# An attention and feed-forward block in 16 batches: operand stacks copied from SBUF to SBUF instead of by way of DRAM, another setup order, and the last batch's output product by halves

## The chip, the core and the metric

The kernel runs on one core of a Trainium2 chip. The metric is the device time of one execution in microseconds (us). The engines are named as in the profile: PE (matrix products and transposes; PEld is its weight load), DVE (vector), ACT (scalar, activations), POOL (GpSimd), SP (issues most DMAs; its queue is SPq). DMA engines move data between DRAM and SBUF, or within SBUF. PSUM has eight banks, named bank[0] to bank[7] in the code.

## The reference

For each of 16 batches with 128 tokens `x` (512 wide) and 128 context rows `ctx` (256 wide; the last 16 rows are the "dca" rows):

```python
xn = layernorm(x)
q = ln_head(xn @ Wq + bq)                      # 16 heads of 32
k, v = ctx[:112] @ Wk + bk, ctx[:112] @ Wv + bv; k = ln_head(k)
kd, vd = split(ctx[112:] @ Wkv_dca + bkv_dca);  kd = ln_head(kd)
att = softmax(q k^T / sqrt(32)) v + softmax(q kd^T / sqrt(32)) vd
x1 = x + att @ Wo + bo
f = layernorm(x1)                              # then an 8-bit FFN:
y = relu(fakequant(f) @ fakequant(kernel) + fakequant(bias))
out = x1 + fakequant(y)
```

`ln_head` normalises each head's 32 values and applies a gain and a shift. `fakequant` rounds to 127 steps of the row's (or column's) largest magnitude.

## The kernel before

**Stages.** Every engine has its own program. All of them call `step(L, A, N, Bt, C, D)` once for each t from -3 to 17. In a step each engine works on up to six batches at different stages: L = t+3 (load, layer norm of x), A = t+2 (transposes of x and ctx; k, q and v products), N = t+1 (head norm, high and low parts, stacks, first half of the scores), Bt = t (rest of the scores, softmax, weighing of values, transposed context), C = t-1 (output product, x1, second layer norm, FFN product), D = t-2 (quantised result). Batch 0 is A in step -2, N in step -1 and Bt in step 0. Step -1 is called the fill step below. Steps 1 to 13 have all six stages. In steps 14 to 17 the pipe drains: step 14 has N = 15, Bt = 14, C = 13, step 15 has Bt = 15 and C = 14, step 16 has C = 15, step 17 has D = 15.

**Order.** The order on each engine is the order in which `step` is written. Engines wait for one another through semaphores (`Signal`, `ParitySignal`), and each engine does its instructions strictly in its order. A helper's instruction carries the helper's line (L565 is ACT's `copy`, L1193 is every split product on PE).

**Split operands.** Products run on a high and a low part of each operand. `q_hi, q_lo, k_hi, k_lo` are [128, 4, 128] in fp16. For the scores PE reads `q_stack` and `k_stack` (two buffers each, by the parity of the batch), in which the 128 partitions hold four slots of 32 (slot, head dimension). The slots of `k_stack` are (k_hi, k_lo, k_hi, k_lo), those of `q_stack` (q_hi, q_hi, q_lo, q_lo). So one product over 128 partitions sums high and low terms. In each step SP fills the stacks by way of the DRAM tensor `stack_scratch`: four writes (L365, L367, L370, L372), each with the part twice, then, after waits for all writes of that stack, one read each of 512 KB (L376 for k, L379 for q). PE reads the stacks first in `scores(0)` and `scores(1)` of batch N (L1275), late in the step, after the FFN product of batch C (L1417) and ahead of the context transposes of batch Bt (L1430) and the v product of batch A:

```python
if N is not None:
    pe.wait_ge(*kstack_in.of(N))
    pe.wait_ge(*qstack_in.of(N))
    scores(0)
    scores(1)
```

The context transposes wait for POOL's `combine` (L489, the tile `finals`), which waits for DVE's `normalise` (L996, L1002), which waits for PE's `weigh` (L1306).

**Setup.** The weights are split, and constants are made, in the first steps. In step -2: on ACT `setup_squares`, `setup_selectors` (the tile `sel`, L565) and `setup_columns` (magnitudes of the FFN kernel, L611). In step -1: on PE `setup_dca(0)` and `(1)` (L1241), `setup_values` (L1227), `setup_ffn` (L1248 and L1254), and `setup_output` (L1262, the product that makes the output bias) behind `scores(1)`; on DVE `setup_squares` (L895), `setup_columns`, `setup_maxima`. In steps 0 and 1 on DVE: `low_output` (L850), `setup_ffn(0)` and `(1)` (L953, L954), `setup_output` (L937) and `setup_ffn_bias` (L942 to L946). `bias_split` and `ones3` are 128 partitions high, of which three hold something.

**Last batch.** Batch 15 is handled as all others: context transposes into bank[6] (L1430), copy to `cT_hi` on ACT, `cT_lo` on DVE (L1013), output product (L1193), x1 (L1091), layer norm and FFN steps that alternate between DVE, POOL (L457, L461, L528, L499, L521) and ACT (L762, L793, L787), and `finish` on DVE (L978), followed by the store.

## Time and profile before

| | |
|---|---|
| runs | 392.56 and 396.11 us, median 394.34 |
| the profiled execution's own time | 396.52 us |
| its span | 394.7 us |
| outside its span | 1.8 us |
| PE busy | 332.4 us (84%) |
| DVE busy | 313.4 us (79%) |
| ACT busy | 216.8 us (55%) |
| POOL busy | 180.0 us (46%) |
| DMA queue of SP | 55.17 MB, 42.3% of 16 engines' span |

The span is the time from the first to the last recorded instruction, and all starts below are counted from its start. Busy shares are averages over steps of different kinds. A matmul's end is modelled, so back-to-back products read as overlapping. In the rows of a timeline, the figure in brackets is how long the engine was idle just before, and behind the arrow stands what ended that. "issue" is time in which the engine waited for nothing that the profile shows, and a wait for a DMA's landing can stand there.

### The profile page before, as it was taken

Reading aid. Unit: us, or ns where it says so; the run is one execution under the profiler, and the core shown is the slowest. Engines: PE = TensorE matmul, PEld = TensorE weight load, DVE = VectorE, ACT = ScalarE, POOL = GpSimd, SP = SyncE. Lnnn points to the kernel's source line nnn. Section 1 sums busy time; section 2 is a strip of 40 time slices with the busy share of each in tenths; the row PEclk is TensorE's granted clock in tenths of the full one; section 3 lists DMA queues with packets and bytes.
Section 4 is the critical chain, followed back from the end, with each engine's and each line's share of the span. In section 5 each row is a group of like instructions: output and inputs, shape, how many; then the busy total and the mean of one; then the engine's idle time right before and its main releaser. Section 6 shows DMA issues by size and latency. Waiting matters only on the chain.

```text
span 394.7 us, 7650 instructions
## 1 busy us (share of the span) xinstructions
PE 332.4 (84%) x2383; PEld 264.1 (67%) x2383; DVE 313.4 (79%) x829; ACT 216.8 (55%) x396; POOL 180.0 (46%) x267
## 2 busy tenths in 40 slices
PE   1494968798999999999999999999999898869720
PEld 1353646687787878788778787878777777657500
DVE  4989745799889898989888989898979796965442
ACT  2276554455376657575747565757575656542311
POOL 7301321415363737382728383838272726252532
PEclk9998889999899999999999999999999999997965
DMA  8760452607153627181728181727271607260001
GB/s 274 223 246 1 144 194 80 199 13 247 30 179 106 233 80 265 47 273 39 229 83 271 46 296 40 266 69 258 70 240 49 224 28 243 72 199 2 27 27 53
DMA packets 40036, 55.92 MB, mean 142 GB/s; under 512 B 8249, under 2 KB 26941, under 8 KB 39997
## 3 DMA queue, kind: packets, MB, share of 16 engines
q1 hardware_dynamic: 39628, 55.17, 42.3%
q8 instruction: 19, 0.31, 0.4%
q10 hardware_dynamic: 368, 0.27, 0.3%
q14 instruction: 21, 0.16, 0.1%
HBM read 33.93 MB, written 21.50 MB: 140 GB/s over the span
## 4 chain that ended last, share of the span: by engine, by line
PE 61%; issue 12%; DVE 12%; POOL 6%; ACT 3%; SPq 3%; DMA 2%; DVEq 0%; POOLq 0%; ACTq 0%
PE bank L1193 28%; PE bank L1306 10%; PE bank L1275 3%; PE bank L1286 3%; PE bank L1287 2%; SPq L296 2%; PE bank L1417 2%; POOL finals L489 2%; PE bank L1430 2%; PE bank L1199 2%; PE bank L1350 1%; PE bank L1345 1%; DVE neg_max L989 1%; DMA bias_split<-bias_parts 1%; PE bank L1219 1%
## 5 line engine op out<-in xcount | busy, mean ns | idle before, releaser
L1306 PE MATMUL bank<-v_aug,prob_store 128*128 128x66 f32 x512 | 67.8, 276 | 4.2 <-DVE seg_out L1002 2.8
L470 POOL TENSOR_TENSOR k_lo<-wkv_raw,k_hi 128x448 f16<-128x448 f32 x16 | 16.7, 1041 | 118.0 <-issue 110.5
L1306 PEld LDWEIGHTS bank<-v_aug,prob_store 128*128 128x128 f32 x512 | 64.1, 194 | 5.8 <-issue 3.9
L676 ACT ACTIVATE prob_store<-bank,exp_scale 128x512 f32<-128x512 f32 x64 | 42.2, 685 | 25.0 <-PE bank L1287 24.5
L989 DVE TENSOR_REDUCE neg_max<-bank 128x4 f32<-128x448 f32 (+1 forms) x128 | 45.1, 415 | 11.0 <-PE bank L1275 10.9
L687 ACT ACTIVATE wkv_raw<-bank,affine 128x448 f32<-128x448 f32 (+1 forms) x32 | 22.4, 747 | 44.1 <-PE bank L1345 43.7
L489 POOL TENSOR_TENSOR finals<-seg_out 128x128 f32<-128x128 f32 x64 | 34.5, 547 | 14.3 <-DVE seg_out L1002 13.5
L1286 PE MATMUL bank<-q_stack,k_stack 128*128 128x128 f16 x256 | 33.9, 220 | 1.4 <-ACT maxT L565 1.4
L1287 PE MATMUL bank<-maxT,sel 128*128 128x128 bf16 x256 | 33.7, 219 | 0.0
L1286 PEld LDWEIGHTS bank<-q_stack,k_stack 128*128 128x128 f16 x256 | 26.4, 104 | 5.5 <-issue 3.8
L1275 PE MATMUL bank<-k_stack,q_stack 128*128 128x128 f16 x256 | 20.7, 226 | 10.7 <-issue 10.5
L1193 PE MATMUL bank<-wq_hi,xT_hi 128*128 128x512 f32 x64 | 29.7, 464 | 0.0
L1002 DVE TENSOR_TENSOR seg_out<-bank,rden 128x256 f32<-128x256 f32 x64 | 27.2, 424 | 2.9 <-POOL finals L489 0.6
L1193 PE MATMUL bank<-wo_hi,cT_hi 128*128 128x512 f32 x64 | 27.6, 431 | 1.7 <-DVE cT_lo L1013 1.7
L1275 PEld LDWEIGHTS bank<-k_stack,q_stack 128*128 128x128 f16 x256 | 17.1, 101 | 17.4 <-issue 15.2
L996 DVE RECIPROCAL rden<-bank 128x8 f32<-128x8 f32 x64 | 13.1, 204 | 18.4 <-PE bank L1306 18.1
L1193 PE MATMUL bank<-wo_lo,cT_hi 128*128 128x512 f32 x64 | 26.2, 410 | 0.0
L1193 PE MATMUL bank<-wo_hi,cT_lo 128*128 128x512 f32 x64 | 26.0, 407 | 0.0
L1193 PE MATMUL bank<-wq_lo,xT_hi 128*128 128x512 f32 x64 | 25.3, 395 | 0.0
L1193 PE MATMUL bank<-wq_hi,xT_lo 128*128 128x512 f32 x64 | 25.2, 394 | 0.0
L1287 PEld LDWEIGHTS bank<-maxT,sel 128*128 128x128 bf16 x256 | 25.1, 98 | 0.0
L499 POOL TENSOR_TENSOR wq_raw<-wq_raw,fk_scale 128x512 f32<-128x512 f32 x16 | 20.4, 1278 | 9.4 <-ACT wq_raw L793 9.4
(202 smaller groups left out, 900.5 us busy)
## 6 DMA issues: line engine op xcount, KB each, us to landing
k_stack<-stack_scratch SPq DMA_DIRECT2D x16, 512.0 KB, 3.4
q_stack<-stack_scratch SPq DMA_DIRECT2D x16, 512.0 KB, 4.7
x_in<-in_x SPq DMA_DIRECT2D x16, 256.0 KB, 4.2
stack_scratch<-k_hi SPq DMA_DIRECT2D x16, 256.0 KB, 2.2
stack_scratch<-q_hi SPq DMA_DIRECT2D x16, 256.0 KB, 2.7
stack_scratch<-k_lo SPq DMA_DIRECT2D x16, 256.0 KB, 2.7
stack_scratch<-q_lo SPq DMA_DIRECT2D x16, 256.0 KB, 2.8
out<-finals SPq DMA_DIRECT2D x16, 256.0 KB, 3.6
```

Of the source, the lines that this page charges most:

```text
L470: g.tensor_tensor(lo[:, :, 0:keys], blocks(n)[:, :, 0:keys], hi[:, :, 0:keys], ALU.subtract).then_inc(done.sem, 1)
L489: g.tensor_tensor(ctx_out[:, HG * gr:HG * (gr + 1)], seg_out[:, gr % 2, :, 0], seg_out[:, gr % 2, :, 1], ALU.add).then_inc(ctx_ready.sem, 1)
L499: g.tensor_tensor(f_z, f_z, fk_scale[:], ALU.mult).then_inc(zs_ready.sem, 1)
L676: s.activation(flat(probs[:, gr % 2]), bank[4 + gr % 2][:, :], ACT.Exp, scale=exp_scale[:, 0:1]).then_inc(probs_ready.sem, 1)
L687: s.activation(n.rearrange("p (c n) -> p c n", n=P)[:, :, 0:keys], src, ACT.Identity, bias=shift, scale=gain).then_inc(n_ready.sem, 1)
L989: v.tensor_reduce(neg_max[:, HG * gr:HG * (gr + 1), seg], s4[:, :, lo:hi], AX.X, ALU.max, negate=True).then_inc(max_ready.sem, 1)
L1002: v.tensor_tensor(seg_out[:, gr % 2], pv[:, :, 0:2 * HD].rearrange("p h (s d) -> p h s d", d=HD), rden[:, gr % 2].unsqueeze(3).to_broadcas ...
L1193: last = mm(dst, a[:, c, 0:m], w[:, c, :], start=first, stop=bias is None and c == end and a is xT_l)
L1275: last = mm(bank[4 + gr % 2][:, P * h:P * (h + 1)], q_stack[:, b.parity, h, gr], k_stack[:, b.parity, h, gr], start=True, stop=True)
L1286: mm(at, k_stack[:, Bt.parity, h, gr], q_stack[:, Bt.parity, h, gr], start=True, stop=False)
L1287: last = mm(at, sel[:, hh], maxT[:], start=False, stop=True)
L1306: last = mm(bank[6 + gr % 2][:, VW * h:VW * (h + 1)], probs[:, gr % 2, h], v_aug[:, Bt.parity, HG * gr + h], start=True, stop=True)
```

## The change

It has four parts.

1. `stack_scratch` goes. SP copies each part straight from SBUF into its slot of the stack, once per slot: eight transfers a step of 128 KB each (new L365), in the order k_hi, q_hi, k_lo, q_lo (for batch 0: q_hi, q_lo, k_hi, k_lo). The wait for the last readers of the buffer (`shifted_ready` of batch N-2) now stands ahead of all of them. The writers of the parts wait for `kstack_in`/`qstack_in` of the batch before, where they waited for the puts.
2. The setup moves. On PE `setup_output` stands at the start of step -1, `setup_dca(0)` ahead of the k transposes, and the selectors, `low_output` and other pieces of setup move on ACT and DVE as the diff shows. In step 0 PE does its whole q product before `shifted(0)`. POOL sets `v_aug` at the start. `bias_split` and `ones3` are used with three partitions.
3. In the steps without an A (14 on), `scores(0)` and `(1)` of batch N stand ahead of the FFN product of C.
4. For batch 15 the context is transposed and its output product made by halves, in other banks, and most of its small steps run on DVE alone.

```diff
-        bias_split = sb("bias_split", [P, 3, D], BF16)
+        bias_split = sb("bias_split", [3, 3, D], BF16)
-        kstack_in, qstack_in = parity_signal("kstack_in", 16), parity_signal("qstack_in", 16)
+        kstack_in, qstack_in = parity_signal("kstack_in", 64), parity_signal("qstack_in", 64)
...
(SP, step)
-                    put = stack_scratch[N.parity]
-                    pair = put.rearrange("w s (d g) n -> w (s d) (g n)", g=HG)
...
-                    sp.dma_start(slots[0, :, 0::2], twice(k_hi)).then_inc(k_put.sem, 16)
...
-                    sp.wait_ge(*k_put.of(N))
-                    sp.dma_start(k_to, pair[0]).then_inc(kstack_in.sem(N), 16)
-                    sp.wait_ge(*qhi_put.of(N))
-                    sp.wait_ge(*qlo_put.of(N))
-                    sp.dma_start(q_to, pair[1]).then_inc(qstack_in.sem(N), 16)
+                    k_to, q_to = k_stack[:, N.parity], q_stack[:, N.parity]
+                    def spread(part, to, slots, landed):
+                        for slot in slots:
+                            sp.dma_start(to[HD * slot:HD * (slot + 1)].rearrange("d g c n -> d g (c n)"),
+                                         flat(part[:])).then_inc(landed.sem(N), 16)
+                    def high_keys():
+                        sp.wait_ge(*khi_ready.of(N))
+                        sp.wait_ge(*dcacols_ready.of(N, 1))
+                        spread(k_hi, k_to, (0, 2), kstack_in)
...
+                    def low_queries():
+                        sp.wait_ge(*qlo_ready.of(N))
+                        spread(q_lo, q_to, (2, 3), qstack_in)
...
(POOL)
             def low_values():
                 pool.wait_ge(wvhi_ready.sem, 2)
+                pool.wait_ge(wd_centred.sem, 1)
...
(ACT, step)
                 if N is not None:
+                    if N.first():
+                        setup_dca(0)
                     normed(kT_ready, 6, MAIN, 2, k_n, kn_ready, klo_ready)
...
                         setup_squares()
-                        setup_selectors()
+                        squared_keys()
                         setup_columns()
+                        setup_heads()
...
                 if N is not None and N.first():
                     heads(A)
-                    setup_dca(1)
+                    setup_wo()
                     setup_values()
                     setup_ffn()
-                    setup_wo()
+                    setup_selectors()
+                if Bt is not None and final(Bt):
+                    act.wait_ge(*attn_ready.of(Bt.back(1)))
+                    for half in range(2):
+                        act.wait_ge(tailT_ready.sem, half + 1)
+                        copy(half_chunks(cT_hi, half), half_chunks(tail_bank[half][:, :].rearrange("p (c n) -> p c n", n=P), half)
+                             ).then_inc(tailhi_ready.sem, 1)
...
(DVE, step)
                         setup_affine()
-                        setup_pairs()
+                        setup_squares()
                 if Bt is not None and Bt.first():
+                    low_query()
                     low_output()
                     setup_ffn(0)
...
                 if C is not None and C.first():
                     setup_ffn(1)
-                    setup_ffn_bias()
...
+                if Bt is not None and final(Bt):
+                    normalise(0)
...
+                    if final(C):
+                        dve.wait_ge(*ln2_steps.of(C, 7))
+                        dve.wait_ge(*fint_ready.of(C.back(1)))
+                        v.tensor_scalar(f_rnd, f_cent, f_small[:, 8:9], ROUND, ALU.mult, ALU.add).then_inc(frnd_ready.sem, 1)
...
+                if C is not None and final(C):
+                    dve.wait_ge(*ffn_ready.of(C))
...
+                    v.scalar_tensor_tensor(f_z, bank[0][:, :], f_small[:, 10:11], fk_scale[:], ALU.mult, ALU.mult
+                                           ).then_inc(zs_ready.sem, 1)
...
(PE, step)
                     if Bt.first():
                         pe.wait_ge(sel_made.sem, 2)
+                if N is not None and N.first():
+                    setup_output()
...
+                if N is not None and A is None:
+                    early_scores()
+                if Bt is not None and final(Bt):
+                    pe.wait_ge(*qn_ready.of(Bt))
+                    tail_context(0)
                 if C is not None:
...
-                if N is not None:
-                    pe.wait_ge(*kstack_in.of(N))
-                    pe.wait_ge(*qstack_in.of(N))
-                    scores(0)
-                    scores(1)
-                    if N.first():
-                        setup_output()
+                if N is not None and A is not None:
+                    early_scores()
+                if Bt is not None and final(Bt):
+                    tail_context(1)
```

`early_scores` is the two waits, `scores(0)` and `scores(1)`. `tail_context(half)` transposes two of the four chunks of the context into bank[2] or bank[5] once two of its four groups are combined.

On SP, the stack transfers of one full step stood so, from the first put to the store of an earlier batch (`y_dcaT` is used as a buffer for the residual x):

```order
L365 DMA stack_scratch<-k_hi 128x2x512
L367 DMA stack_scratch<-q_hi 128x2x512
L370 DMA stack_scratch<-k_lo 128x2x512
L372 DMA stack_scratch<-q_lo 128x2x512
L376 DMA k_stack<-stack_scratch 128x2048
L379 DMA q_stack<-stack_scratch 128x2048
L384 DMA y_dcaT<-in_x 128x512
L391 DMA v_aug<-dca_scratch 16x16x32
L341 DMA out<-finals 128x512
```

and stand so after the change:

```order
L365 DMA k_stack<-k_hi 32x4x512 x2
L365 DMA q_stack<-q_hi 32x4x512 x2
L365 DMA k_stack<-k_lo 32x4x512 x2
L365 DMA q_stack<-q_lo 32x4x512 x2
L402 DMA y_dcaT<-in_x 128x512
L409 DMA v_aug<-dca_scratch 16x16x32
L350 DMA out<-finals 128x512
```

Six transfers became eight, and none of them waits for another.

On PE, the end of the fill step before, from the q product's bias on (dca transposes, dca values, FFN kernel columns, scores of batch 0, output bias):

```order
L1199 MATMUL bank<-bias_split,ones 128x512
L1241 MATMUL bank<-ident,wq_raw 128x128 x4
L1227 MATMUL bank<-wd_raw,y_dcaT 128x512 x4
L1248 MATMUL bank<-ident,prob_store 128x128 x4
L1254 MATMUL bank<-ident,fk_cols 128x128 x8
L1275 MATMUL bank<-k_stack,q_stack 128x128 x8
L1262 MATMUL bank<-wo_raw,bv_sum 128x512 x4
```

After the change the same product for the output bias stands at that step's start, ahead of the transposes of ctx and x (first five rows), and the end of the step has no product for it (last five):

```order
L1344 MATMUL bank<-wo_raw,bv_sum 128x512 x4
L1403 MATMUL bank<-ident,y_in 128x128 x2
L1411 MATMUL bank<-ident,x_norm 128x128 x4
L1323 MATMUL bank<-ident,wq_raw 128x128 x4
L1441 MATMUL bank<-ident,wq_raw 128x112 x4
...
L1280 MATMUL bank<-bias_split,ones 128x512
L1329 MATMUL bank<-ident,prob_store 128x128 x4
L1309 MATMUL bank<-wd_raw,y_dcaT 128x512 x4
L1336 MATMUL bank<-ident,fk_cols 128x128 x8
L1357 MATMUL bank<-k_stack,q_stack 128x128 x8
```

The four matmuls for the output bias and one group of dca transposes moved from behind the products of the step to ahead of them.

On PE, the last batch's context (L1430) stood behind the FFN product of batch 14, and the output product behind it:

```order
L1306 MATMUL bank<-v_aug,prob_store 128x66 x4
L1417 MATMUL bank<-fk_int,f_intT 128x512 x4
L1430 MATMUL bank<-ident,finals 128x128 x4
L1193 MATMUL bank<-wo_hi,cT_hi 128x512
```

and after the change stands on both sides of that product:

```order
L1388 MATMUL bank<-v_aug,prob_store 128x66 x4
L1530 MATMUL bank<-ident,finals 128x128 x2
L1544 MATMUL bank<-fk_int,f_intT 128x512 x4
L1530 MATMUL bank<-ident,finals 128x128 x2
L1274 MATMUL bank<-wo_hi,cT_hi 128x512
```

Half of the transposes moved ahead of the FFN product of batch 14.

## Rows read from the trace of the kernel before

**Rows 1.** Windows of the span: length, busy of each engine (x instructions), PEclk, DMA share, GB/s.
```profile
31.10:62.00 30.90, 22.34 (x85) 14.61 (x84) 19.92 (x43) 15.38 (x29) 8.07 (x11) 0.83 0.33 108
...
81.10:101.60 20.50, 18.53 (x137) 15.10 (x136) 17.78 (x46) 10.58 (x20) 8.18 (x11) 0.92 0.43 137
101.60:334.60 233.00, 224.22 (x1743) 185.23 (x1741) 203.97 (x572) 147.73 (x277) 124.57 (x179) 1.00 0.47 154
...
353.50:375.60 22.10, 18.27 (x117) 13.59 (x114) 11.81 (x35) 6.68 (x11) 7.65 (x10) 0.85 0.04 14
375.60:394.70 19.10, 2.50 (x8) 0.78 (x8) 6.84 (x20) 3.33 (x5) 5.85 (x6) 0.56 0.11 41
```

**Rows 2.** Timeline of PE, scores and context transposes: start, length, line, tiles, [idle before].
```profile
78.85 0.61 PE L1275 MATMUL bank<-k_stack,q_stack 128*128 128x128 f16 x8 [2.28 <-issue]
79.30 0.61 PE L1430 MATMUL bank<-ident,finals 128*128 128x128 f32 x4
...
101.58 0.60 PE L1430 MATMUL bank<-ident,finals 128*128 128x128 f32 x4
...
236.52 0.65 PE L1430 MATMUL bank<-ident,finals 128*128 128x128 f32 x4 [0.26 <-POOL finals L489]
...
255.52 0.66 PE L1430 MATMUL bank<-ident,finals 128*128 128x128 f32 x4 [0.25 <-POOL finals L489]
...
334.62 0.61 PE L1430 MATMUL bank<-ident,finals 128*128 128x128 f32 x4
...
353.09 0.61 PE L1275 MATMUL bank<-k_stack,q_stack 128*128 128x128 f16 x8 [2.68 <-issue]
353.54 0.72 PE L1430 MATMUL bank<-ident,finals 128*128 128x128 f32 x4
```

**Rows 3.** Timeline of SP's queue in one full step.
```profile
263.93 0.38 SPq L365 DMA_DIRECT2D stack_scratch<-k_hi  x1
...
265.54 0.43 SPq L372 DMA_DIRECT2D stack_scratch<-q_lo  x1
...
268.53 0.37 SPq L379 DMA_DIRECT2D q_stack<-stack_scratch  x1
```

**Rows 4.** DMA issues: tensors, count, KB each, median us from issue to landing.
```profile
q_stack<-stack_scratch SPq DMA_DIRECT2D x16, 512.0 KB, 4.7
...
stack_scratch<-q_lo SPq DMA_DIRECT2D x16, 256.0 KB, 2.8
```

**Rows 5.** Timeline of the fill step, PE and ACT.
```profile
26.83 1.98 ACT L565 ACTIVATE sel<-sel_rows 128x1792 bf16<-128x1792 bf16 x2
...
37.18 0.98 PE L1345 MATMUL bank<-ident,wq_raw 112*128 112x112 f32 x4 [3.31 <-DVE wq_raw L1042]
...
51.89 0.63 PE L1248 MATMUL bank<-ident,prob_store 128*128 128x128 f32 x4 [1.78 <-ACT kv_dca L565]
...
53.87 1.97 PE L1254 MATMUL bank<-ident,fk_cols 128*128 128x128 f32 x8 [1.35 <-DVE fk_cols L932]
...
57.10 3.67 PE L1262 MATMUL bank<-wo_raw,bv_sum 128*128 128x512 f32 x8 [0.41 <-ACT fk_inv L565]
```

**Rows 6.** Timeline of step 1, PE, third weighing of the values.
```profile
96.58 1.08 PE L1306 MATMUL bank<-v_aug,prob_store 128*128 128x66 f32 x8 [1.80 <-DVE seg_out L1002]
```

**Rows 7.** Timeline of the drain, from the output product of batch 14 to the last result.
```profile
355.76 0.76 PE L1193 MATMUL bank<-wo_hi,cT_hi 128*128 128x512 f32 x1 [0.17 <-DVE cT_lo L1013]
...
360.89 0.23 PE L1360 MATMUL bank<-identb,max_parts 128*128 128x128 bf16 x1
...
375.58 0.69 DVE L1091 TENSOR_TENSOR fk_raw<-bank,y_dca 128x512 f32<-128x512 f32 x1 [3.23 <-PE bank L1193]
...
381.57 0.72 ACT L762 ACTIVATE f_int<-wo_raw,minus_round 128x512 bf16<-128x512 f32 x1 [9.94 <-POOL wo_raw L528]
...
386.34 1.26 POOL L499 TENSOR_TENSOR wq_raw<-wq_raw,fk_scale 128x512 f32<-128x512 f32 x1 [4.81 <-ACT wq_raw L793]
...
391.51 0.75 DVE L978 SCALAR_TENSOR_TENSOR finals<-wo_raw,f_small,fk_raw 128x512 f32<-128x512 f32 x1 [2.12 <-DMA out<-finals]
```

More of the change, by code:

```diff
@@ L350, in step @@
                 if N is not None:
-                    put = stack_scratch[N.parity]
-                    pair = put.rearrange("w s (d g) n -> w (s d) (g n)", g=HG)
-                    k_to, q_to = rows(k_stack[:, N.parity]), rows(q_stack[:, N.parity])
-                    if N.has(2):
-                        sp.wait_ge(*kstack_in.of(N.back(2)))
-                        sp.wait_ge(*qstack_in.of(N.back(2)))
-                    slots = put.rearrange("w s p n -> w p s n")
-                    def twice(part):
-                        return flat(part[:]).unsqueeze(1).to_broadcast([P, 2, XC * P])
@@ L395, in step @@
                     store(D.back(1))
[L398 removed]
+            sp.wait_ge(tiles_made.sem, 7)
             run(sp, step)
@@ L494, in step @@
                     setup_rows()
-                if D is not None:
+                if D is not None and not final(D):
                     pool.wait_ge(*z_ready.of(D))
@@ L555, in step @@
                     combine(3)
-            run(pool, step, {-2: setup_values})
+            run(pool, step, {-2: setup_selected})
         @block.scalar
@@ L1050, in step @@
                     head_means(N)
-                if C is not None:
+                if D is not None and final(D):
+                    finish(D.back(1))
+                if C is not None and not final(C):
                     low_part(cT_lo, cT_hi, bank[6][:, :], chi_ready, attn_ready, C, clo_ready)
+                if C is not None and final(C):
+                    for half in range(2):
+                        dve.wait_ge(tailhi_ready.sem, half + 1)
+                        v.tensor_tensor(half_chunks(cT_lo, half),
+                                        half_chunks(tail_bank[half][:, :].rearrange("p (c n) -> p c n", n=P), half),
+                                        half_chunks(cT_hi, half).bitcast(FP32), ALU.subtract
+                                        ).then_inc(taillo_ready.sem, 1)
                 if N is not None and not N.second():
@@ L1062, in step @@
                         setup_queries()
+                if Bt is not None and Bt.first():
+                    low_part(xT_lo, xT_hi, bank[0][:, :], xhi_ready, q_ready, A, xlo_ready)
                 if Bt is not None:
@@ L1167, in step @@
                     normalise(3)
+                    if final(Bt):
+                        finish(D.back(1))
                 if A is not None:
@@ L1198, in split_product @@
                         pe.wait_ge(bias_split_ready.sem, 48)
-                    last = mm(dst, ones3[:, 0:m], bias, start=False, stop=True)
+                    last = mm(dst, ones3[0:3, 0:m], bias, start=False, stop=True)
                 return last
@@ L1312, in step @@
                         pe.wait_ge(sel_made.sem, 2)
+                if N is not None and N.first():
+                    setup_output()
                 if A is not None:
@@ L1360, in step @@
                     tr(bank[1][:, :].bitcast(BF16)[:, 0:P], max_parts[:], identb[:]).then_inc(maxP_ready.sem, 1)
+                if Bt is not None and not Bt.first():
+                    transposed_maxima()
                 if A is not None:
@@ L1386, in step @@
                     shifted(1)
+                if Bt is not None and Bt.first():
+                    transposed_maxima()
+                if Bt is not None and not Bt.first():
+                    first_shifted()
                 if A is not None:
@@ L1392, in step @@
                 if N is not None and N.first():
-                    setup_dca(1)
+                    setup_columns_wide()
                     setup_values()
-                    setup_ffn()
+                    setup_scales()
+                if Bt is not None and Bt.first():
+                    first_shifted()
                 if Bt is not None:
```

241 lines of the change are left out of this document (152 added, 89 removed).

## The prediction

> **What bounds the kernel now.** I read the windows first, cut at the places where PE transposes the context, because PE is the busiest engine. The reader is to see three regimes. From 101.6 to 334.6 us PE is busy for 224.2 of 233.0 us at the full clock (2.4 GHz) [rows 1]: twelve full steps, bound by PE. In the fill step (31.1 to 62.0) PE is busy for 22.3 of 30.9 us, and its granted clock is 0.83 on average. From 353.5 on, the clock is 0.85, and in the last 19.1 us PE works for 2.5 [rows 1]: setup and drain are bound by chains across the engines.
>
> Then I read PE's timeline at the scores and the context transposes. The twelve intervals from 101.58 to 334.62 sum to 233.04 us, 19.42 each. One that has no wait for a stack lasts 255.52 - 236.52 = 19.00, and there the context transposes wait 0.25 us for POOL's `finals` [rows 2]. So 19.0 is the floor that the PE chain sets, and what lies over it is stall. The kernel shows such stalls as "issue" before `scores(0)`: 2.28 us in step 0 and 2.68 in step 14 [rows 2]. What PE waits for there is told by SP's queue: the read of `q_stack` is issued at 268.53 and lands a median of 4.7 us later, at 273.2, though q_lo's put was issued as early as 265.54 [rows 3, 4]. PE is about to need it then. The trip through DRAM is two landings in a row, and every late issue shows at PE.
>
> **The change part by part.** The sum is made against the profiled execution, 396.5 us, of which 394.7 are span and 1.8 lie around it. The median of the runs shown is 394.34, 2.2 us below it.
>
> *Full steps (1 to 13).* Removed per step: four puts and two reads, with the second landing. Added: eight copies of 128 KB, 0.4 us of SP's time each by the issues of [rows 3], 3.4 us in all against some 2.4 for six. Behind them on SP stand the loads of x and ctx two steps ahead and the store, which have many microseconds to spare in a 19 us step. The cover: the last copy is issued about 1 us after q_lo was (266.5), PE wants the stack at about 273.9, so it may take 7 us to land. The trace of before has no copy within SBUF. The nearest row is the put, SBUF to DRAM, twice the bytes, 2.8 us [rows 4], and four puts (1 MB, as much as the eight copies write) were issued in 2.0 us and had landed by 268.5, when the read behind them was issued [rows 3]. That is 4.6 us for the megabyte. Ends: 2 us (a small put that is alone) and, if no two copies overlapped, 8 x 2.8 = 22.4 us. I take 5 us, as the four puts. Then no step waits for a stack. What is late next is `finals`, at the 19.0 us floor, so the gain is 233.04 - 12 x 19.0 = 5.0, of which I take 4.6, since the step that enters this state gives back some 0.4 us of the wait that `scores(0)` hid. Ends: 0 and 5.0.
>
> The Trainium skill speaks against these copies: its page "SBUF — State Buffer", section "Door 1: The DMA port swizzle", says that a transfer over 32 partitions reaches only 8 of 16 ports, each of about 27 GB/s, and its page "DMA: Bandwidth & Descriptors", section "Rules for kernel authors", advises one transfer over 128 partitions in place of several over parts. An estimate from these pages is 1 MB at 218 GB/s, 4.8 us, plus about 2 us fixed, 6.8 us from first issue to last landing against some 10 us of cover, so by it too the stall goes and the sum stays, with less to spare; the measured puts (4.6 us for the megabyte) had all ports, so no row here shows the penalty. If more than the ports is lost, it is the rival "slow copies" below.
>
> *Setup, fill step.* The product for the output bias, 3.67 us at the end of the step, moves to its start, where PE waits 3.31 us for `kt` [rows 5]: 3.6 gained, since DVE's chain to `kt` sets the time there, and that chain gets shorter too (the sums of squares and the heads' logarithms move a step forward, and the 1.98 us for `sel` leave ACT's queue ahead of it [rows 5]). I count another 1.2 us for this. The waits of 1.78 and 1.35 us before the FFN columns [rows 5] go, as the values' product now stands between the two transposes: 3.1. The clock: a mean of 0.83 between the levels 1.2 and 2.4 GHz is 34% of 30.9 us at the lower one, 10.5 us, which costs up to 5 us of PE time. With the waits gone I take 1.6 back. Against it: `sel` is made last on ACT, and PE's first transpose of step 0 waits for it. ACT has wo_hi, two values, two scales and the 1.98 us of `sel` in a row there, about 1 us longer than PE. Sum 3.6 + 1.2 + 3.1 + 1.6 - 1.0 = 8.5. Ends: 3 (only the moved product, partly covered) and 13 (PE work alone at full clock, with the waits out).
>
> *Step 0.* The 2.28 us stall goes. DVE then comes late: q_lo, wo_lo and the first half of the FFN kernel stand in one piece ahead of `normalise(0)`, and PE's third weighing will wait about 0.6 us for it. Gain 1.5 (ends 0 and 2.3). In step 1 the bias preparation has left DVE, so the wait of 1.80 us for `seg_out` goes [rows 6]. The interval 79.30 to 101.58 is 22.28 us, 3.3 over the floor. The clock of 0.92 in it [rows 1] is the rest, 1.6 us. I take 3.0 (ends 1.8 and 3.3).
>
> *Step 14.* `scores(0)` now stands ahead of the FFN product and finds its stacks landed about 2 us earlier than asked for: the idle 2.68 goes [rows 2], and 2.6 is gained. Without that idle the output product of batch 14 does not run at the lower clock. It took 360.89 - 355.76 = 5.1 us [rows 7], and half of this at the other level. Gain 2.5; the ends are 0, if the short waits that stay keep the clock down, and 2.6.
>
> *Last batch.* 5.2 us after the context transposes x1 starts at 375.58. By halves the second copy, difference and transposes are half as long and the first ones lie beside the FFN product of batch 14; I take 1.5. Behind it: rounding on DVE alone saves about 1.0 of the 6.0 us to `f_int`. `f_z` and its scale become one DVE instruction of about 0.7 in place of 2.0 us (385.6 to 387.6). The last chain to `finish` is 3.9 us (387.6 to 391.51) [rows 7] and becomes 2.9, with `finish` of batch 14 now in it. Sum 1.5 + 1.0 + 1.3 + 1.0 = 4.8, less 0.6 for DVE instructions in a row that ran beside POOL's: 4.2. Ends 1 and 5.
>
> Three partitions in place of 128 for the bias products change neither their count nor their columns: 0. POOL's `low_values` waits longer in step -2, with the v product, its reader, some 8 us away: 0.
>
> Total: 4.6 + 8.5 + 1.5 + 3.0 + 2.6 + 2.5 + 4.2 = 26.9. Span 367.8, time 369.6. The median run is 2.2 us faster than the profiled one, part of which is stall that the change removes anyway; I forecast 369.0.
>
> **The rivals.** *The setup is bound elsewhere.* DVE is busy for 19.9 of 30.9 us in the fill step [rows 1], and instructions of ACT and DVE that the move lets collide are not seen in the sum. Then the fill step gives 3, step 1 1.8, the product of batch 14 no clock and the drain 2: 4.6 + 3 + 1.5 + 1.8 + 2.6 + 0 + 2 = 15.5, time 381. For it: a chain of one engine after another has many places for a wait of half a microsecond. Against it: the waits that go are all named in rows.
>
> *Only the transfers tell.* The moves in the setup and the drain give nothing, because the engine that is late is the same. Then 4.6 + 2.3 + 2.6 = 9.5, time 387. Against it stands the 3.67 us product that leaves the end of the fill step.
>
> *Slow copies (slower than before).* The copies into 32 partitions land one after another or at a small rate. PE waits for the last one before `scores(0)` in 14 steps. The first issue is at 263.9 and PE wants the stack at 273.9, so it decides from 10 us for the eight. The rest of the sum is 22 us, 1.6 per step, so the kernel is slower from 11.6 us on. At 14 us for the eight copies each step gets 4 us longer: 394.7 + 14 x 4 - 22 + 1.8 = 430. Without any overlap (22.4 us) it is far more. For it: no such copy is in the trace. Against it: four puts of the same bytes took 4.6 us, with DMA engines busy 47% of the time [rows 1], a share that halves when 2 MB per step become 1.
>
> **How the numbers follow.** The forecast has 0.72, the rival of the setup 0.16, only the transfers 0.07, slow copies 0.05. The forecast's own range is 363 to 375. For 8 in 10 I add most of the setup's rival: 362 to 380. A difference under 2% of 394 (7.9 us) is about what a measurement of this kernel cannot tell from no change. Faster by more is 386.5 or less: the forecast and the first rival, and a part of the second, 0.91; within 2%: 0.05; slower: 0.04.
>
> **What would show it right or wrong.** In the profile after: no idle "issue" before the scores in full steps, intervals of 19.0 between context transposes, with the 0.25 us wait for `finals` in nearly all. Landings of the copies of 2 to 3 us. The fill step about 22 us long and granted clock over 0.9 in it. Steps 0 and 1 about 17.5 and 19.2 between context transposes. The output product of batch 14 about 2.7 us long. From x1 of batch 15 to the end about 16.5 us. It is wrong if scores still wait (copies), if the fill step stays over 26 us (setup), or if the clock stays at the lower level in the drain.

## The result, and the profile after

The changed kernel takes 380.73 us (median of 11 runs, 378.34 to 382.13), the kernel before 396.95 (10 runs, 391.55 to 399.85). The ratio is 0.966, 95% interval 0.962 to 0.971: faster. The forecast was 369.0 with a range of 362 to 380, so the time lies 0.7 us outside the range. Forecast was 6.4% less than the median of before then shown (394.34), measured are 3.4% by the ratio. Some executions take over 1.5% longer than the fastest of the same kernel; the ratios leave them out (here five of the ten of the kernel before), the medians do not.

The profiled execution took 381.35 us, of which 379.5 are span. The windows of the kernel after are cut at the same places as before (the transposes that begin step 0, the context transposes, the x1 of batch 15); only the first starts at the same time instead. They show length, busy time of PE, weight load, DVE, ACT, POOL (x instructions), granted clock, DMA share and GB/s:

```profile
31.00:54.30 23.30, 20.73 (x93) 12.40 (x91) 19.57 (x45) 17.40 (x31) 8.27 (x11) 1.00 0.38 80
54.30:70.10 15.80, 13.66 (x116) 11.10 (x116) 14.89 (x29) 8.76 (x16) 5.39 (x9) 1.00 0.76 138
70.10:89.40 19.30, 19.28 (x146) 15.43 (x146) 17.75 (x46) 11.41 (x22) 8.50 (x13) 1.00 0.39 92
89.40:325.20 235.80, 232.00 (x1742) 184.84 (x1741) 205.46 (x572) 148.03 (x277) 124.02 (x178) 1.00 0.52 99
325.20:344.40 19.20, 15.01 (x119) 11.81 (x120) 15.99 (x44) 8.85 (x17) 9.17 (x13) 0.96 0.49 85
344.40:364.20 19.80, 15.93 (x114) 12.45 (x112) 10.04 (x32) 7.17 (x13) 8.94 (x11) 0.96 0.04 14
364.20:379.50 15.30, 2.50 (x8) 0.78 (x8) 9.72 (x26) 1.21 (x2) 1.25 (x2) 0.58 0.13 51
```

The setup, step 1 and the drain are shorter, as forecast. The twelve full steps are not: PE is busy for 232.0 us in them where it was busy for 224.2 [rows 1], although its instructions are the same in number (x1742 or 1743). PE does no more work, and yet works 7.8 us longer.

PE's timeline at the scores (L1357), the transposes that begin step 0 (L1403) and the context transposes (L1554), the answer to [rows 2]:

```profile
51.47 0.61 PE L1357 MATMUL bank<-k_stack,q_stack 128*128 128x128 f16 x8 [1.06 <-issue]
...
54.33 0.44 PE L1403 MATMUL bank<-ident,y_in 128*128 128x128 f32 x2 [0.83 <-ACT sel L585]
...
70.07 0.66 PE L1554 MATMUL bank<-ident,finals 128*128 128x128 f32 x4 [0.88 <-POOL finals L509]
...
89.39 0.66 PE L1554 MATMUL bank<-ident,finals 128*128 128x128 f32 x4
...
266.50 0.66 PE L1554 MATMUL bank<-ident,finals 128*128 128x128 f32 x4 [0.25 <-POOL finals L509]
...
286.14 0.66 PE L1554 MATMUL bank<-ident,finals 128*128 128x128 f32 x4 [0.25 <-POOL finals L509]
...
325.15 0.66 PE L1554 MATMUL bank<-ident,finals 128*128 128x128 f32 x4
...
342.28 0.66 PE L1357 MATMUL bank<-k_stack,q_stack 128*128 128x128 f16 x8 [1.98 <-issue]
...
344.44 1.06 PE L1554 MATMUL bank<-ident,finals 128*128 128x128 f32 x4
```

No full step waits for a stack any more, and the wait of 0.25 us for `finals` stands in nine of the twelve, both as forecast. But a step lasts 286.14 - 266.50 = 19.64 us, and the twelve sum to 325.15 - 89.39 = 235.76, an average of 19.65 where the floor was taken as 19.0. And in step 14 a wait of 1.98 us before the scores stays.

Where the floor rose is found by laying the PE timelines of one step of each kernel beside each other. Start by start they have the same pitch, but for two places, the bias products. Before, the weight loads (first fence) and the products (second) at the first of them, over 128 partitions, were:

```profile
244.73 0.13 PEld L1199 LDWEIGHTS bank<-bias_split,ones 128*112 128x112 bf16 x1
244.95 0.19 PEld L1193 LDWEIGHTS bank<-wq_hi,xT_hi 128*128 128x128 f32 x1
```

```profile
244.72 0.39 PE L1193 MATMUL bank<-wk_hi,yT_lo 128*112 128x512 f32 x1
244.95 0.38 PE L1199 MATMUL bank<-bias_split,ones 128*112 128x512 bf16 x1
244.98 0.58 PE L1193 MATMUL bank<-wq_hi,xT_hi 128*128 128x512 f32 x1
245.40 0.40 PE L1193 MATMUL bank<-wq_lo,xT_hi 128*128 128x512 f32 x1
```

In the kernel after, over three partitions, in the same two views:

```profile
255.42 0.12 PEld L1280 LDWEIGHTS bank<-bias_split,ones 3*112 3x112 bf16 x1 [0.38 <-issue]
255.77 0.19 PEld L1274 LDWEIGHTS bank<-wq_hi,xT_hi 128*128 128x128 f32 x1 [0.23 <-issue]
```

```profile
255.09 0.40 PE L1274 MATMUL bank<-wk_hi,yT_lo 128*112 128x512 f32 x1
255.42 0.42 PE L1280 MATMUL bank<-bias_split,ones 3*112 3x512 bf16 x1
255.77 0.50 PE L1274 MATMUL bank<-wq_hi,xT_hi 128*128 128x512 f32 x1
256.10 0.39 PE L1274 MATMUL bank<-wq_lo,xT_hi 128*128 128x512 f32 x1
```

From the last k product to the second q product it was 245.40 - 244.72 = 0.68 us and is 256.10 - 255.09 = 1.01, 0.33 more. The second bias product of the step stands behind the q product and ahead of a weighing of values: from the last q product to the first product behind that weighing it was 1.30 us and is 1.59, 0.29 more. Both figures repeat within 0.02 us in every full step. Together they are 0.62 of the 0.64 us that a step has over the floor. The rows of the weight load tell how: before, both weight loads run under the product ahead of them; now the narrow one waits 0.38 us and the wide one behind it 0.23 us, and PE's starts are late by as much. Over the whole profile after, the waits of the bias products' weight load are one row (total us, times, longest). The second fence is the same row of the kernel before:

```profile
PEld bank L1280 <- issue: 11.6, 31, 0.4
```

```profile
PEld bank L1199 <- issue: 4.5, 16, 0.3
```

### The profile page after: what moved, and what is told of

The parts are those of the page before. It is cut to its first block, busy times and chain, and to the rows that moved or that the text cites. A ratio compares the mean times of both kernels' runs of the same rounds, so it can differ in the third digit from the quotient of the medians.

```text
span 379.5 us, 7637 instructions
## 1 busy us (share of the span) xinstructions
PE 336.1 (89%) x2383; PEld 258.3 (68%) x2383; DVE 315.6 (83%) x836; ACT 214.9 (57%) x394; POOL 175.2 (46%) x262
## 4 chain that ended last, share of the span: by engine, by line
PE 58%; DVE 7%; POOL 7%; issue 5%; DMA 2%; ACT 1%; SPq 1%; POOLq 0%; DVEq 0%; ACTq 0%
PE bank L1274 31%; PE bank L1388 9%; POOL finals L509 5%; PE bank L1368 3%; PE bank L1554 3%; PE bank L1369 3%; PE bank L1280 2%; PE bank L1357 2%; PE bank L1544 2%; POOL x_small L566 1%; PE bank L1446 1%; DVE seg_out L1036 1%; PE bank L1411 1%; PE bank L1441 1%; DMA k_stack<-k_lo 1%
## 5 line engine op out<-in xcount | busy, mean ns | idle before, releaser
L1388 PEld LDWEIGHTS bank<-v_aug,prob_store 128*128 128x128 f32 x512 | 62.0, 191 | 6.5 <-issue 3.3
L1274 PE MATMUL bank<-wq_hi,xT_hi 128*128 128x512 f32 x64 | 28.1, 439 | 0.0
L1274 PE MATMUL bank<-wo_hi,cT_hi 128*128 128x512 f32 x64 | 26.5, 415 | 1.7 <-DVE cT_lo L1099 0.9
L1274 PE MATMUL bank<-wo_lo,cT_hi 128*128 128x512 f32 x64 | 25.3, 395 | 0.0
L1055 DVE TENSOR_REDUCE qk_ss<-wkv_raw 112x16 f32<-112x512 f32 (+1 forms) x32 | 21.6, 677 | 2.0 <-ACT wkv_raw L689 1.0
L519 POOL TENSOR_TENSOR wq_raw<-wq_raw,fk_scale 128x512 f32<-128x512 f32 x15 | 19.3, 1285 | 8.5 <-ACT wq_raw L827 8.5
L1357 PE MATMUL bank<-k_stack,q_stack 128*128 128x128 f16 x256 | 20.0, 222 | 3.0 <-issue 3.0
```

Source lines behind the costliest of these rows:

```text
L519: g.tensor_tensor(f_z, f_z, fk_scale[:], ALU.mult).then_inc(zs_ready.sem, 1)
L1055: v.tensor_reduce(qk_ss[0:rows, n], grouped(sq[0:rows]), AX.X, ALU.add).then_inc(done.sem, 1)
L1274: last = mm(dst, a[:, c, 0:m], w[:, c, :], start=first, stop=bias is None and c == end and a is xT_l)
L1357: last = mm(bank[4 + gr % 2][:, P * h:P * (h + 1)], q_stack[:, b.parity, h, gr], k_stack[:, b.parity, h, gr], start=True, stop=True)
L1388: last = mm(bank[6 + gr % 2][:, VW * h:VW * (h + 1)], probs[:, gr % 2, h], v_aug[:, Bt.parity, HG * gr + h], start=True, stop=True)
```

## The experiments

All kernels were timed in three rounds against the kernel before, but for a_bias64 (one time). One table for all; the steps are from each profile: the sum of the twelve full steps (context transposes to context transposes), and step 14.

| kernel | stacks by | rows of the bias products | twelve steps | step 14 | time, median | ratio to before (95%) |
|---|---|---|---|---|---|---|
| before | DRAM | 128 | 233.04 | 18.92 | 396.95 | 1 |
| after | SBUF | 3 | 235.76 | 19.29 | 380.73 | 0.966 (0.962 to 0.971) |
| a_bias128 | SBUF | 128 | 228.47 | 20.47 | 372.71 | 0.937 (0.933 to 0.941) |
| a_bias32 | SBUF | 32 | 235.94 | 21.09 | 381.21 | 0.961 (0.956 to 0.965) |
| a_bias64 | SBUF | 64 | 235.71 | 20.30 | 379.02 | |
| a_bias3_twice | SBUF | 3, twice | 241.37 | 21.11 | 394.39 | |
| b_bias3 | DRAM | 3 | 236.51 | 20.98 | 403.06 | 1.016 (1.011 to 1.020) |
| b_direct | SBUF | 128 | 228.62 | 20.98 | 389.12 | 0.981 (0.977 to 0.985) |
| b_setup | DRAM | 128 | 230.36 | 20.48 | 379.17 | 0.962 (0.955 to 0.968) |
| a128_scratch | DRAM | 128 | 229.50 | 20.46 | 376.11 | 0.954 (0.947 to 0.962) |
| a128_late14 | SBUF | 128 | 228.61 | 20.47 | 370.00 | 0.939 (0.931 to 0.946) |
| a128_actq | SBUF | 128 | 228.33 | 20.46 | 372.87 | 0.941 (0.932 to 0.950) |
| a128_notail | SBUF | 128 | 228.51 | 19.92 | 378.20 | 0.958 (0.952 to 0.964) |

### The bias products

**a_bias128**: the kernel after, with the bias products over 128 partitions.

```diff
-        bias_split = sb("bias_split", [3, 3, D], BF16)
+        bias_split = sb("bias_split", [128, 3, D], BF16)
...
+            g.memset(bias_split[:], 0.0).then_inc(tiles_made.sem, 1)
...
-                    last = mm(dst, ones3[0:3, 0:m], bias, start=False, stop=True)
+                    last = mm(dst, ones3[0:128, 0:m], bias, start=False, stop=True)
```

The bias product of the dca values in the setup is changed alike.

> The kernel after, but bias_split and ones3 with 128 partitions again in the bias products. Theory 'few rows': each bias product over 3 partitions costs PE about 0.3 us more than one over 128 (0.62 us a step in the traces), so the full steps go back to about 19.0 to 19.1 us and the time falls by about 9 us, to 371 to 373. Rival 'paced by the copies': the 19.63 us of a full step are set by the transfers into the stacks and the bias products only fill the wait; then waits of about 0.6 us appear before the scores and the time stays at 379 to 381.

Measured 372.71 us, and 228.47 us for the twelve steps, 19.04 each: theory "few rows", with 7.3 us back in the full steps. Waits before the scores come back in one full step only, with 0.33 us. The rival falls. The time also lies inside the forecast's range (362 to 380), so without the narrow products the kernel would not have left it. Outside the full steps the two profiles differ too: the context transposes of step 0 come 3.6 us earlier (66.45), and this is there before the fill step begins (see a_bias3_twice), but step 1 takes 21.02 us in place of 19.32, at a granted clock of 0.91 in place of 1.00, and step 14 takes 1.2 us more. Why the clock falls there without the narrow products is left open.

**b_bias3**: the same edit the other way round, in the kernel before.

> The kernel before with the bias products over 3 partitions, nothing else. Theory 'few rows': 0.62 us more PE time in each of 14 steps, 8.7 us, of which the waits before the scores (10.5 us in 8 steps) hide a part: 4 to 8 us slower than before, ratio 1.010 to 1.020, full steps of 19.6 us without a wait before the scores. Rival 'no cost of its own': ratio 1.000.

Ratio 1.016, some 6 us slower: under 2%, but the interval (1.011 to 1.020) is clear of 1. Its steps without a wait before the scores last 19.6 us. The same three rows cost the kernel before what they cost the kernel after, less the stalls that they cover there: the waits before the scores are 1.5 us in four full steps, where they were 5.5 in six.

**a_bias32** and **a_bias64**: as a_bias128, with 32 and 64 in place of 128.

> The kernel after with the bias products over 32 partitions, of which three hold something. If the cost hangs on the three rows themselves, 32 rows cost as little as 128: 371 to 373 us. If any product over fewer than 128 rows pays for a switch in the array, it costs what three rows cost: 380 to 381 us, full steps of 19.6 us.

> The kernel after with the bias products over 64 partitions. If everything under 128 rows pays, full steps of 19.63 us as with 3 and 32, and a time of 380 to 381; if only 32 rows or fewer pay, full steps of 19.03 and 372.

Both run as with three rows: 235.94 and 235.71 us for the twelve steps. On the same chip a_bias32 took 381.21 us against the 372.71 of a_bias128. The timeline of PE in a_bias64 around the first bias product of a step:

```profile
252.05 0.40 PE L1275 MATMUL bank<-wk_hi,yT_lo 128*112 128x512 f32 x1
252.38 0.42 PE L1281 MATMUL bank<-bias_split,ones 64*112 64x512 bf16 x1
252.73 0.50 PE L1275 MATMUL bank<-wq_hi,xT_hi 128*128 128x512 f32 x1
```

From start to start it is 0.33 and 0.35 us, the same as with three rows. It isn't the three rows that are slow: any of the three sizes under 128 pays the same.

**a_bias3_twice**: each narrow product done twice in a row, with `ones3` at one half.

```diff
-            g.memset(ones3[0:3, :], 1.0).then_inc(tiles_made.sem, 1)
+            g.memset(ones3[0:3, :], 0.5).then_inc(tiles_made.sem, 1)
...
+                    mm(dst, ones3[0:3, 0:m], bias, start=False, stop=False)
                     last = mm(dst, ones3[0:3, 0:m], bias, start=False, stop=True)
```

> The kernel after with ones3 at 0.5 and each bias product over three partitions done twice in a row (same sum). Theory 'a switch costs': the 0.3 us are paid at the change between products over 128 rows and products over few, so the second narrow product adds only its own pass of about 0.23 us: 0.46 us a step, full steps of 20.1 us, 387 to 389 us. Rival 'each narrow product is slow': the second costs 0.23 + 0.3 as the first: 1.06 us a step, full steps of 20.7 us, 395 to 398 us.

The weight loads and then the products at the first pair of a step:

```profile
264.57 0.12 PEld L1280 LDWEIGHTS bank<-bias_split,ones 3*112 3x112 bf16 x1 [0.38 <-issue]
264.62 0.12 PEld L1281 LDWEIGHTS bank<-bias_split,ones 3*112 3x112 bf16 x1
265.14 0.19 PEld L1274 LDWEIGHTS bank<-wq_hi,xT_hi 128*128 128x128 f32 x1 [0.39 <-issue]
```

```profile
264.57 0.42 PE L1280 MATMUL bank<-bias_split,ones 3*112 3x512 bf16 x1
264.83 0.37 PE L1281 MATMUL bank<-bias_split,ones 3*112 3x512 bf16 x1
265.14 0.50 PE L1274 MATMUL bank<-wq_hi,xT_hi 128*128 128x512 f32 x1
```

The second narrow weight load does not wait, and the second product starts 0.26 us behind the first, about a normal pass. Only the first narrow load and the first wide one behind wait. The steps last 241.37 / 12 = 20.11 us, 0.47 more than in the kernel after: theory "a switch costs", the rival's 20.7 is excluded. The time does not bear this out by itself: it was 394 to 395 us in three of four runs, nearer to the rival's 395 to 398, and 386.6 in one. The profile is of one of the three, and its context transposes of step 0 come 5.1 us later than in the kernel after (75.15). Nearly all of this is there when the fill step begins, with the product for the output bias: at 37.81 against 33.06 (28.80 in a_bias128). Ahead of it PE does the q product of step -2:

```profile
34.03 0.63 PE L1274 MATMUL bank<-wq_lo,xT_hi 128*128 128x512 f32 x1
34.46 0.63 PE L1274 MATMUL bank<-wq_hi,xT_lo 128*128 128x512 f32 x1
...
35.25 0.40 PE L1274 MATMUL bank<-wq_lo,xT_hi 128*128 128x512 f32 x1
35.48 0.40 PE L1274 MATMUL bank<-wq_hi,xT_lo 128*128 128x512 f32 x1
```

Products that start 0.43 us apart, as in the drain of the kernel before at a granted clock of 0.50 (356.0 to 360.5), start 0.23 apart from here on; in the kernel after they do so from 28.62 on. The windows give a granted clock of 1.00 at both paces, so why the pace doubles at another moment in each profile stays open. The full steps, all at the fast pace, do not depend on it.

The Trainium skill, page "TensorEngine Tiling (Array Packing)", section "Tiling Modes", says that changing the tiling mode drains TensorE, and counts 128, 64 and 32 rows as modes. The rows agree in kind: the wait stands at each change between 128 rows and fewer and not between two narrow products. What it costs here is 0.3 us for the way there and back.

### The transfers

**b_direct**: the kernel before with part 1 alone (the eight copies of the diff ahead, in one order for all batches).

> The kernel before with part 1 alone: eight copies from SBUF to SBUF instead of four writes and two reads. Theory of the prediction: the stalls of full steps, of step 0 and of step 14 go, 9.5 us faster, ratio 0.976. Theory 'as long a trip': eight issues of 0.62 us and a landing of 4.7 us are 9.7 us from first issue to last landing, against 9.4 by way of DRAM, so the waits before the scores stay: ratio 0.995 to 1.005. Rival 'slow copies': ratio above 1.01.

Ratio 0.981 (0.977 to 0.985), 7.6 us faster by it: nearly the 9.5 us of the prediction, and "as long a trip" falls as a statement on the time. Of this 4.4 us are in the full steps (233.04 to 228.62), but none in step 14, which takes 20.98 us where it took 18.92. But the cover is nearly used up. The copies in one full step of the kernel after, on SP's queue, and in a fence of their own the page's rows of DMA issues (KB each, median us to landing), the answers to [rows 3, 4]:

```profile
274.85 1.20 SPq L365 DMA_DIRECT2D k_stack<-k_hi  x2
276.09 1.25 SPq L365 DMA_DIRECT2D q_stack<-q_hi  x2
277.44 1.20 SPq L365 DMA_DIRECT2D k_stack<-k_lo  x2
278.68 2.51 SPq L365 DMA_DIRECT2D q_stack<-q_lo  x2
```

```profile
q_stack<-q_lo SPq DMA_DIRECT2D x32, 128.0 KB, 4.7
k_stack<-k_hi SPq DMA_DIRECT2D x32, 128.0 KB, 3.3
```

A pair of issues takes 1.2 us, 0.6 each where 0.42 were counted, and the landing grows from 3.3 to 4.7 us with the copies that are under way. The last copy is issued 0.6 us behind 278.68 and lands a median of 4.7 us later, at about 284.0; PE wants it at 285.3. That is 9.2 us from first issue to last landing, where the prediction took 5; the DRAM route has 9.3 (263.9 to 273.2 [rows 3, 4]). Windows of DMA (share, GB/s) show how the two routes differ; the first is the kernel after while the copies are under way, the second the kernel before with its four puts of the same 1 MB:

```profile
276.00:283.00 7.00, 7.00 (x66) 5.86 (x64) 5.02 (x18) 4.19 (x8) 4.83 (x7) 1.00 1.06 156
```

```profile
263.90:268.50 4.60, 4.60 (x35) 3.53 (x34) 4.39 (x17) 2.47 (x6) 3.89 (x5) 1.00 0.69 228
```

The copies into 32 partitions keep all DMA engines busy (1.06) and move 156 GB/s; the puts moved 228 at 0.69. So the copies are slower per byte than the puts. They differ from them in two things, the 32 partitions that they write and the way within SBUF instead of to DRAM, and no run here separates the two. A penalty for 32 partitions is in the direction of the Trainium skill's page "SBUF — State Buffer", section "Door 1: The DMA port swizzle"; what was measured is slower than the estimate of 218 GB/s and 6.8 us from it.

If both routes take 9 us, why is one faster? A likely reason is that the trip by way of DRAM hangs on SP: the reads are issued only when the puts have landed, and behind other things. In b_direct the waits before the scores are 0.2 to 0.3 us in three full steps. In b_setup, by way of DRAM, they are 0.35 to 0.79 in five. One row from each timeline of PE, b_direct first:

```profile
269.70 0.49 PE L1277 MATMUL bank<-k_stack,q_stack 128*128 128x128 f16 x6 [0.29 <-issue]
```

```profile
127.57 0.61 PE L1364 MATMUL bank<-k_stack,q_stack 128*128 128x128 f16 x8 [0.79 <-issue]
```

That the scatter comes from the second landing rather than from the issue was argued, not tested apart.

**a128_scratch**: a_bias128 with part 1 undone.

> a_bias128 with part 1 undone: four writes to DRAM and two reads back a step (for batch 0 in the new order of the parts). By the prediction's terms for the copies (4.6 in the full steps, up to 2.3 in step 0, up to 2.6 in step 14) it is 5 to 9 us slower than a_bias128: 378 to 382, with waits before the scores in several full steps. Rival 'the new orders hide the trip anyway': 372 to 374.

376.11 us (371.8 to 378.6), ratio 0.954 against 0.937 for a_bias128 (intervals apart): slower, by 3.4 us on the medians and 6.8 by the ratios, less than the 378 to 382 expected. The profiled run was the fastest of the four, and has only 1.0 us more in the full steps. So the copies' gain is real, and its size varies from run to run with the stalls of the other route.

### The setup

**b_setup**: the kernel before with part 2 alone, and its bias products over 128 partitions.

> The kernel before with part 2 alone (the new setup order; bias products over 128 partitions; stacks by way of DRAM; scores of the last steps and last batch as before). By the prediction's terms (fill step 8.5, step 0 at most 1.5, step 1 3.0) it is 11 to 13 us faster than before: ratio 0.967 to 0.972. Rival 'the setup is bound elsewhere': 4.8 us faster, ratio 0.988.

Ratio 0.962 (0.955 to 0.968), 15 us: above the 11 to 13 us of the prediction's terms. In its profile 9.9 us are gained up to the context transposes of step 0 and 2.9 in step 1, as forecast. Another 2.7 come from fewer stalls in the full steps, which vary. "The setup is bound elsewhere" falls.

### Step 14

**a128_late14**: a_bias128 with part 3 undone.

```diff
-                if N is not None and A is None:
-                    early_scores()
...
-                if N is not None and A is not None:
+                if N is not None:
                     early_scores()
```

> a_bias128 with part 3 undone: in the steps without an A the scores stand behind the FFN product of C again. By the prediction (scores find their stacks landed) this costs 2 to 2.6 us: 375. Theory 'the copies end the step': in step 14 the last copy lands when it lands, and the FFN product (0.9 us at the full clock) stands before or behind the wait: 371.5 to 373.5, no difference.

370.00 us, ratio 0.939 against 0.937, and step 14 at 20.47 us as in a_bias128: no difference. The prediction's 2.6 us for it do not exist in this kernel. Neither profile has a wait before the scores in step 14, so the pair does not show what the order is worth where PE does wait, as in the kernel after.

**a128_actq**: a_bias128, with the copies of q_lo of batch 15 issued by ACT behind its second exponential.

```diff
-                        low_queries()
+                        if not final(N):
+                            low_queries()
...
+                if N is not None and final(N):
+                    act.wait_ge(*qlo_ready.of(N))
...
+                        act.dma_start(q_stack[HD * slot:HD * (slot + 1), N.parity].rearrange("d g c n -> d g (c n)"),
+                                      flat(q_lo[:])).then_inc(qstack_in.sem(N), 16)
```

> a_bias128, with the two copies of q_lo of batch 15 issued by ACT, behind its second exponential, instead of by SP behind the copies of k_lo. Theory 'the copies end step 14': the last landing comes 1 to 2 us earlier, step 14 takes 18 to 19.5 us instead of 20.5, and the time falls by 1 to 2 us, to 370 to 372. Rival 'step 14 is bound by PE at the lower clock': step 14 stays at 20.5 us and the time at 371 to 374.

The copies are issued from 325.54 on, 2.6 us earlier than in a_bias128 (328.16). Step 14 stays at 20.46 us and the time at 372.87: the rival. The second half of step 14 in a128_actq:

```profile
325.40:336.40 11.00, 10.99 (x65) 10.36 (x66) 6.34 (x22) 3.73 (x6) 6.10 (x9) 0.53 0.79 137
```

PE is busy for 10.99 of 11.0 us at a granted clock of 0.53, the lower of its two levels but for a few per cent. It was at the full clock in the 9.5 us before, in which it worked for 7.65 us. There is no wait left; PE at half its clock sets the end. In the profile of the kernel after the clock in the second half of this step is 0.91, PE is done sooner, and then it waits for the stack: 1.98 us. Both ways the step takes 19 to 21 us.

### The last batch

**a128_notail**: a_bias128 with part 4 undone (`final(batch)` gives False for every batch).

> a_bias128 with part 4 undone: batch 15 like all others, its small steps shared between DVE, POOL and ACT. By the prediction's term it is 4.2 us slower (1 to 5): 377. Rival 'DVE alone is as slow': 372 to 374.

378.20 us against 372.71: 5.5 us, and 5.3 by the spans of the two profiles (376.5 and 371.2). The term was 4.2. From the context transposes of batch 14 to x1 of batch 15 it takes 21.8 us against 19.4, from there to the end 19.1 against 15.4; its step 14 is 0.6 us shorter. But 1.7 of the 2.4 us ahead of x1 are not the halves: the output product of batch 14 takes 4.6 us (338.12 to 342.68) against 2.9, at a granted clock of 0.60. The halves themselves, from the end of that product to x1, give 0.4 us (14.7 against 14.3) where 1.5 were counted, and the steps behind x1 give 3.75 where 2.7 were counted; together 4.2.

## Why the prediction was right or wrong

By its own steps, all from the profiled executions (396.5 to 381.35, 15.2 us):

| step of the prediction | forecast | measured |
|---|---|---|
| up to step 0, the fill step (62.00, now 54.33) | 8.5 | 7.7 |
| step 0 (17.30 to 15.74) | 1.5 | 1.6 |
| step 1 (22.28 to 19.32) | 3.0 | 3.0 |
| twelve full steps | 4.6 | -2.7 |
| step 14 | 2.6 | -0.4 |
| output product of batch 14 and last batch | 2.5 + 4.2 | 6.1 |

**The step that failed** is one sentence: "Three partitions in place of 128 for the bias products change neither their count nor their columns: 0." It isn't 0 but 0.63 us per step. It turned a gain of 4.6 into a loss of 2.7 in the full steps, 7.3 of the 11.7 us that are missing. a_bias128 shows it by undoing it (228.47 us, 19.04 a step, the floor that was forecast), b_bias3 by adding it alone. The edit was seen as a smaller operand; it is a change of the form of a product between products of another form, and no row of such a product among wide ones was looked for.

**The second miss** is step 14. "Finds its stacks landed about 2 us earlier than asked for" was wrong in the kernel after: moving the scores ahead made PE ask sooner for a stack that lands when it lands, 1.98 us later. Counted from the context transposes that begin the step, the scores start after 342.28 - 325.15 = 17.13 us, where it was 353.09 - 334.62 = 18.47 [rows 2], so the stack came 1.3 us sooner. But the FFN product, which ran ahead of the wait, now stands behind it: from the scores to the context transposes it is 344.44 - 342.28 = 2.16 us where it was 353.54 - 353.09 = 0.45, and the step is 0.4 us longer. The landing was put at 2 to 3 us and was 3.3 to 4.7, the issue at 0.42 and was 0.6. Step 0 to step 13 have the cover for this and step 14 has not. Nor would an earlier landing have helped where the clock falls (a128_actq).

**Right in size, not for the reason given.** The output product of batch 14 runs at the full clock, 347.00 to 349.88, 2.9 us where 2.7 were forecast. The condition was that the idle time before the scores goes, and it did not go: it is 1.98 us. Windows of the kernel after from the scores to the output product, and over that product:

```profile
342.30:347.00 4.70, 4.00 (x24) 2.70 (x25) 2.25 (x6) 1.28 (x2) 1.26 (x1) 0.64 0.15 54
347.00:350.00 3.00, 3.00 (x13) 2.24 (x13) 1.55 (x6) 0.00 (x0) 0.00 (x0) 1.00 0.00 0
```

The stretch at the lower clock is still there behind the wait; it now falls on the FFN product and the scores, and is over when the output product starts. So that this term came out was luck. So was, in part, that the stalls of the full steps went: the eight copies take 9.2 us and not 5, and find a cover of 10.4 (274.85 to 285.3).

**What held.** The terms of the setup, of step 0 and of step 1 each within 0.8 us, although each of these steps now holds 0.6 us of narrow products; b_setup shows them without these. The 7.7 us are the sum of two things: the fill step itself, from its first product on, takes 21.3 us (33.06 to 54.33) where it took 30.9 (31.14 to 62.00) and 22 were forecast, and it starts 1.9 us later, which was put at nothing. Its first product before, and after:

```profile
31.14 0.38 PE L1317 MATMUL bank<-ident,y_in 128*128 128x128 f32 x2
```

```profile
33.06 3.60 PE L1344 MATMUL bank<-wo_raw,bv_sum 128*128 128x512 f32 x8
```

From x1 of batch 15 to the end it is 15.3 us, where 16.5 were forecast:

```profile
364.16 0.69 DVE L1149 TENSOR_TENSOR fk_raw<-bank,y_dca 128x512 f32<-128x512 f32 x1 [2.89 <-PE bank L1274]
...
376.36 0.75 DVE L1012 SCALAR_TENSOR_TENSOR finals<-wo_raw,f_small,fk_raw 128x512 f32<-128x512 f32 x1 [0.15 <-DMA out<-finals]
```

DVE alone takes 12.9 us from x1 to `finish` where the three engines took 16.7 [rows 7]. The term of the last batch, 4.2, is thus right as a sum; within it the halves gave 0.4 us instead of 1.5 and the rest more (a128_notail). In the fill step 0.83 us are the wait for `sel`, near the 1.0 that was taken off.

**The rivals.** "The setup is bound elsewhere" had the time 381, and the kernel takes 380.7, but none of its mechanism is there. A time that agrees does not show the cause. "Slow copies" was nearer than its 0.05 says: the eight take 9.2 us and decide from 10.

## What to carry to other kernels

A product over 3, 32 or 64 partitions between products over 128 costs PE a switch there and back: here 0.3 us beside the 0.23 us in which such a product follows another. Pad the few rows with zeros to 128, or put narrow products in a row; a_bias128, the kernel after with that alone undone, beats both kernels (372.7 us). And look in a diff for the edits that are costed at nothing because they only shrink something: each needs a row in which its shape stands among its neighbours.

## What the runs showed of the hardware that was not expected

- The change between 128 rows and 3, 32 or 64 costs 0.3 us of PE time there and back; the weight load, which otherwise runs under the product ahead, waits 0.38 us before and 0.23 to 0.39 behind. Two narrow products in a row pay once.
- Copies of 128 KB within SBUF into 32 partitions filled the DMA engines (share 1.06) at 156 GB/s, where writes to DRAM from 128 partitions moved 228 GB/s at 0.69.
- In step 14 of a128_actq the granted clock fell to 0.53 for 11 us in which PE worked without a pause, behind 9.5 us in which it was busy for 81%; in the kernel after the same stretch had 0.91 and a wait of 2 us. There the clock was at its lower level behind the wait, for some 3.4 us, and full again when the output product started.
- In the setup the granted clock stands at 1.00 while products of 512 columns start 0.43 us apart (up to 34.9 us in a_bias3_twice) and while they start 0.23 apart; elsewhere 0.43 goes with a granted clock of 0.50. A late start of the steps can hide there.
